# Three instead of two unit pairs of an octet cross by DMA, with the word copies shared by two queues

## The edit

Pairs 0, 1 and 2 of each of octets 3 to 6 cross by DMA: 24 units where there were 16. The landing area has three slots where it had two, in one buffer that also holds the early tiles which lay there before. SyncE copies the low words, GpSimd's queue the high words (`fetch`). `ring` has five rows. GpSimd's order is rearranged around the new copies and joins, the loads of the edges are spread over that order, and the scratch for descriptors that GpSimd's queue uses is 4096 bytes.

```diff
-RING = 4
+RING = 5
-CROSSED_FIRST, CROSSED_END, CROSSED_PAIRS = 24, 56, (0, 2)
+CROSSED = (24, 26, 28, 32, 34, 36, 40, 42, 44, 48, 50, 52)
+SLOTS = 3
...
-    return CROSSED_FIRST <= t < CROSSED_END and t % OCT // 2 in CROSSED_PAIRS
+    return t - t % 2 in CROSSED
...
-        xT_sb = sb("xT_sb", [P, QUARTERS, DC, QUARTER])
+        crossing = sb("crossing", [P, 2, SLOTS * N])
+        xT_sb = crossing[:, 0, 0:QUARTERS * DC * QUARTER].rearrange("p (i c n) -> p i c n", i=QUARTERS, c=DC)
...
-        k_parts1 = sb("k_parts1", [P, 2, N], F32R)
+        k_parts1 = crossing[:, 1, 0:2 * N].bitcast(F32R).rearrange("p (a n) -> p a n", a=2)
...
+        def gather_word(eng, t, word, landed):
+            slot = slot_of(t)
+            for unit in (t, t + 1):
+                eng.wait_ge(crossed[unit % RING], crossings(unit) * 16)
+            if pair_of(t) >= SLOTS:
+                eng.wait_ge(joined, 2 * (pair_of(t) - SLOTS + 1))
+            for part in range(2):
+                eng.dma_start(words[part * BLOCK:(part + 1) * BLOCK, slot, word, :, :, :], halves[word:P:2, slot, part * KEYS:(part + 1) * KEYS, :, :]).then_inc(landed[slot], 16)
...
             def cross(t):
-                slot = pair_of(t) % 2
+                slot = slot_of(t)
                 sp.wait_ge(probs_made, t + 1)
-                if pair_of(t) >= 2:
-                    sp.wait_ge(gathered[slot], pair_of(t) // 2 * 64)
+                if slot_uses(t) > 1:
+                    sp.wait_ge(gathered[slot], (slot_uses(t) - 1) * 32)
+                    sp.wait_ge(fetched[slot], (slot_uses(t) - 1) * 32)
...
             def gather_words(t):
-                for part in range(2):
-                    for word in range(2):
-                        sp.dma_start(words[...], halves[...]).then_inc(gathered[slot], 16)
+                gather_word(sp, t, 0, gathered)
...
+            def fetch(o, i):
+                if i < len(crossed_pairs(o)):
+                    gather_word(pool, crossed_pairs(o)[i], 1, fetched)
...
-            for p in range(PAIRS):
-                if p < PAIRS - 1:
-                    find_edges(2 * p + 2)
-                    guard_cols(2 * p + 2)
-                scale_bias(p)
-                if p < PAIRS - 1:
-                    join(2 * p + 3, 0)
-                deviation(p)
-                if p < PAIRS - 1:
-                    join(2 * p + 3, 1)
-                    find_edges(2 * p + 3)
-                    guard_cols(2 * p + 3)
-                bias_x1(p)
-                if p < PAIRS - 2:
-                    for i in range(len(CROSSED_PAIRS)):
-                        join(2 * p + 4, i)
-                if p == 1:
-                    pool.wait_ge(scored, UNITS - OCT)
-                    for t in range(NT):
-                        pool.dma_start(edges[t], adjT[t * P:(t + 1) * P, :]).then_inc(edges_in[t], 16)
+            fetch(2, 0)
+            join(2, 0)
+            find_edges(2)
+            for p in range(PAIRS - 1):
+                odd, even = 2 * p + 3, 2 * p + 4
+                fetch(odd, 0)
+                guard_cols(2 * p + 2)
+                scale_bias(p)
+                fetch(odd, 1)
+                join(odd, 0)
+                fetch(odd, 2)
+                if odd == OCTETS - 1:
+                    load_edges(range(1, 4))
+                find_edges(odd)
+                join(odd, 1)
+                deviation(p)
+                join(odd, 2)
+                if odd == OCTETS - 1:
+                    load_edges(range(4, NT))
+                if even < OCTETS:
+                    fetch(even, 0)
+                guard_cols(odd)
+                bias_x1(p)
+                if even < OCTETS:
+                    fetch(even, 1)
+                    join(even, 0)
+                    fetch(even, 2)
+                    find_edges(even)
+                    join(even, 1)
+                    join(even, 2)
+                if even == OCTETS - 2:
+                    pool.wait_ge(scored, UNITS - OCT)
+                    load_edges(range(1))
+            scale_bias(PAIRS - 1)
+            deviation(PAIRS - 1)
+            bias_x1(PAIRS - 1)
...
-    nc = bacc.Bacc("TRN2", target_bir_lowering=False, num_devices=1)
+    nc = bacc.Bacc("TRN2", target_bir_lowering=False, num_devices=1, dynamic_dma_scratch_size=4096)
```

More of the change, by code:

```diff
@@ L215, in gnn_layers, with slot_of, slot_uses @@
         mlp_banks = [banks[place("mlp", t)[0]] for t in range(NT)]
-        halves = xT_sb[:, :, :, :].rearrange("p i c n -> p (i c n)").bitcast(U16).rearrange("p (s m u n) -> p s m u n", s=2, m=2 * KEYS, u=2)
-        words = k_parts1[:, :, :].rearrange("p a n -> p (a n)").bitcast(U16).rearrange("p (s w k u n) -> p s w k u n", s=2, w=2, k=KEYS, u=2)
+        halves = crossing[:, 0, :].bitcast(U16).rearrange("p (s m u n) -> p s m u n", s=SLOTS, m=2 * KEYS, u=2)
+        words = crossing[:, 1, :].bitcast(U16).rearrange("p (s w k u n) -> p s w k u n", s=SLOTS, w=2, k=KEYS, u=2)
         v_late = wqk_sb[:, :, :, :, :].rearrange("p g w c n -> p (g w c n)").rearrange("p (k g n) -> p k g n", k=KEYS, g=G)
         def pair_of(t):
-            return (t - CROSSED_FIRST) // OCT * len(CROSSED_PAIRS) + CROSSED_PAIRS.index(t % OCT // 2)
-        def crossed_pairs(o):
-            return [t for t in range(OCT * o, OCT * (o + 1), 2) if is_crossed(t)]
+            return CROSSED.index(t - t % 2)
+        def slot_of(t):
+            return pair_of(t) % SLOTS
+        def slot_uses(t):
+            return pair_of(t) // SLOTS + 1
+        def crossed_pairs(o):
+            return [t for t in CROSSED if t // OCT == o]
+        def gather_word(eng, t, word, landed):
[6 more added lines that the diff above has]
+                eng.dma_start(words[part * BLOCK:(part + 1) * BLOCK, slot, word, :, :, :], halves[word:P:2, slot, part * KEYS:(part + 1) * KEYS, :, :]).then_inc(landed[slot], 16)
         def turned_place(t, half):
@@ L265, in gnn_layers @@
         q_made, q_hi_made, q_lo_made = sem("q_made"), sem("q_hi_made"), sem("q_lo_made")
-        crossed, gathered = [sem(f"crossed{r}") for r in range(RING)], [sem(f"gathered{s}") for s in range(2)]
+        crossed, gathered = [sem(f"crossed{r}") for r in range(RING)], [sem(f"gathered{s}") for s in range(SLOTS)]
+        fetched = [sem(f"fetched{s}") for s in range(SLOTS)]
         joined, v_moved = sem("joined"), sem("v_moved")
@@ L370, in cross @@
             def cross(t):
-                slot = pair_of(t) % 2
+                slot = slot_of(t)
                 sp.wait_ge(probs_made, t + 1)
-                if pair_of(t) >= 2:
-                    sp.wait_ge(gathered[slot], pair_of(t) // 2 * 64)
+                if slot_uses(t) > 1:
+                    sp.wait_ge(gathered[slot], (slot_uses(t) - 1) * 32)
+                    sp.wait_ge(fetched[slot], (slot_uses(t) - 1) * 32)
                 sp.dma_start_transpose(halves[:, slot, :, t % 2, :], ring[:, t % RING, HALF:N].bitcast(U16)).then_inc(crossed[t % RING], 16)
             def gather_words(t):
[L380 to L384, removed]
-                for part in range(2):
-                    for word in range(2):
-                        sp.dma_start(words[part * BLOCK:(part + 1) * BLOCK, slot, word, :, :, :], halves[word:P:2, slot, part * KEYS:(part + 1) * KEYS, :, :]).then_inc(gathered[slot], 16)
+                gather_word(sp, t, 0, gathered)
             for h in range(HG):
@@ L396, in _ @@
                                  v_rows[odd * BLOCK:(odd + 1) * BLOCK, KEYS + 2 * part:KEYS + 2 * part + 2, :, :]).then_inc(v_moved, 16)
[L397 to L405, removed]
+            for t in CROSSED:
+                cross(t)
+                if t - 2 in CROSSED:
+                    gather_words(t - 2)
+                cross(t + 1)
+                if t + 2 not in CROSSED:
+                    gather_words(t)
             for first, end in LAST_GROUPS:
@@ L485, in join @@
                 t = crossed_pairs(o)[i]
-                slot = pair_of(t) % 2
-                pool.wait_ge(gathered[slot], (pair_of(t) // 2 + 1) * 64)
+                pool.wait_ge(gathered[slot_of(t)], slot_uses(t) * 32)
+                pool.wait_ge(fetched[slot_of(t)], slot_uses(t) * 32)
                 for u in range(2):
@@ L490, in join, with load_edges @@
                     pool.tensor_copy(turned_place(t + u, 1).bitcast(U16).rearrange("p k (n w) -> p k n w", w=2),
-                                     words[:, slot, :, :, u, :].rearrange("p w k n -> p k n w")).then_inc(joined, 1)
+                                     words[:, slot_of(t), :, :, u, :].rearrange("p w k n -> p k n w")).then_inc(joined, 1)
+            def load_edges(tiles):
+                for t in tiles:
+                    pool.dma_start(edges[t], adjT[t * P:(t + 1) * P, :]).then_inc(edges_in[t], 16)
             for o in range(2):
@@ L975, in multiply @@
                 if first == NT // 2 and crossed_pairs(o):
-                    pe.wait_ge(v_moved, 4 * 16)
+                    if o == CROSSED[0] // OCT:
```

(1 more changed line is left out.)

## The computation

```python
def _L0_gnn_ref(h, adj, Wq, bq, Wk, bk, Wv, bv, Wo, bo):      # 8 heads of 32
    q = split_heads(h @ Wq.T + bq); k = split_heads(h @ Wk.T + bk); v = split_heads(h @ Wv.T + bv)
    scores = jnp.einsum('bhqd,bhkd->bhqk', q, k) * scale
    scores = jnp.where((adj == 0)[None, None, :, :], -jnp.inf, scores)
    attn = jax.nn.softmax(scores, axis=-1)
    out = jnp.einsum('bhqk,bhkd->bhqd', attn, v)
    return out.transpose(0, 2, 1, 3).reshape(b, n, D_MODEL) @ Wo.T + bo

def _L1_gnn_ref(x, adj, W, b):
    mi = jnp.einsum('bkd,od->bko', x, W[:, :Din]); mj = jnp.einsum('bkd,od->bko', x, W[:, Din:])
    a = adj.astype(x.dtype)
    return a.sum(axis=1)[None, :, None] * (mi + b) + jnp.einsum('ij,bjo->bio', a, mj)

x = _layernorm(x + _L0_gnn_ref(x, adj, ...))     # x is (8, 1024, 256)
x = _layernorm(x + _L1_gnn_ref(x, adj, ...))
```

## Baseline

| what | value |
|---|---|
| time, median of 3 runs | 202.75 us (201.52 to 204.99) |
| profiled execution | 202.0 us, its span 200.1 us |
| TensorE matmul busy | 187.1 us (94%) |
| ScalarE busy | 144.3 us (72%) |
| VectorE busy | 140.4 us (70%) |
| GpSimd busy | 79.3 us (40%) |
| transposes by DMA | 16, from issue to landing 3.2 us |
| `probsT` evictions by VectorE | 38, 687 ns each |

### Profiler output for the unedited kernel

The page is one execution under the profiler, slowest core; times in us unless marked ns, Lnnn a source line. Parts: engine busy times, 40 slices in busy tenths (PEclk is TensorE's granted clock), DMA queues, the critical chain, the costliest instruction groups (busy, mean ns, idle before and its releaser), DMA issues. The chain is left out here.

```text
span 200.1 us, 4103 instructions; the slowest of 8 cores (198.5 to 200.1 us)
## 1 busy us (share of the span) xinstructions
PE 187.1 (94%) x1488; PEld 140.6 (70%) x1488; DVE 140.4 (70%) x287; ACT 144.3 (72%) x268; POOL 79.3 (40%) x127
## 2 busy tenths in 40 slices
PE   8799899999999999999999999999999989999970
PEld 8666687866676775856676675667667765899970
DVE  0056775898998899598978759998775850352683
ACT  2145589998998999989988597988859791112452
POOL 1255763949200290073462406455258424330000
PEclk9999999999999999999999999999999999999995
DMA  4989799989899705357394668369716992000023
GB/s 75 277 147 240 169 177 273 224 230 266 131 266 240 194 6 105 109 106 157 59 198 115 76 86 157 107 131 174 85 33 164 285 306 90 0 0 0 5 105 105
DMA packets 29251, 28.38 MB, mean 142 GB/s; under 512 B 19664, under 2 KB 21648, under 8 KB 29104
## 3 DMA queue, kind: packets, MB, share of 16 engines
q1 hardware_dynamic: 24400, 17.05, 37.6%
q0 software_dynamic: 3968, 10.16, 22.5%
q10 hardware_dynamic: 864, 0.92, 1.7%
HBM read 12.52 MB, written 1.05 MB: 68 GB/s over the span
## 5 line engine op out<-in xcount | busy, mean ns | idle before, releaser
L744 DVE CUSTOM_DVE_ANT_0 ring<-scores,mask 128x1024 f32<-128x1024 f32 x64 | 77.0, 1211 | 5.2 <-PE scores L1006 5.1
L615 ACT ACTIVATE ring<-ring,low 128x1024 f32<-128x1024 f32 x64 | 73.4, 1147 | 6.0 <-DVE low L744 5.9
L993 PE MATMUL bank<-ident,ring 128*128 128x128 f32 x448 | 68.4, 277 | 2.9 <-ACT probsT L600 2.3
L993 PEld LDWEIGHTS bank<-ident,ring 128*128 128x128 f32 x448 | 51.7, 140 | 24.1 <-issue 12.4
L1006 PE MATMUL scores<-k_stack,q_stack 128*128 128x512 f32 x128 | 55.8, 465 | 1.3 <-DMA k_stack<-parts 0.9
L600 ACT ACTIVATE probsT<-bank 128x512 f32<-128x512 f32 x64 | 37.8, 591 | 8.6 <-PE bank L993 7.3
L981 PE MATMUL pv<-probsT,v_rows 128*32 128x256 f32 x448 | 34.0, 385 | 0.1
L768 DVE COPY probsT<-bank 128x512 f32<-128x512 f32 x38 | 26.1, 687 | 7.5 <-PE bank L993 7.1
L1006 PEld LDWEIGHTS scores<-k_stack,q_stack 128*128 128x128 f32 x128 | 22.7, 190 | 2.8 <-DVE low L744 2.3
L490 POOL COPY probsT<-k_parts 128x1024 uint16<-128x1024 uint16 x16 | 18.3, 1172 | 12.8 <-DMA k_parts<-xT_sb 12.8
L981 PEld LDWEIGHTS pv<-probsT,v_rows 128*32 128x32 f32 x448 | 13.4, 109 | 10.7 <-issue 4.9
(11 more groups left out here) (101 smaller groups left out, 238.7 us busy)
## 6 DMA issues: line engine op xcount, KB each, us to landing
k_parts<-xT_sb SPq DMA_DIRECT2D x32, 128.0 KB, 3.0
q_stack<-adjT_dram POOLq DMA_DIRECT2D x4, 512.0 KB, 7.7
k_stack<-adjT_dram POOLq DMA_DIRECT2D x4, 512.0 KB, 12.6
mask<-adj_dram POOLq DMA_DIRECT2D x6, 256.0 KB, 8.1
k_stack<-k_parts SPq DMA_DIRECT2D x8, 128.0 KB, 4.9
k_stack<-k_parts POOLq DMA_DIRECT2D x8, 128.0 KB, 4.4
rows<-x_dram SPq DMA_DIRECT2D x1, 1024.0 KB, 13.2
xT_sb<-xT_dram SPq DMA_DIRECT2D x3, 256.0 KB, 6.5
```

Of the source, the lines that this page charges most:

```text
L615: act.activation(ring[:, e % RING, :], ring[:, e % RING, :], ACT.Exp, bias=low[:, e:e + 1], scale=-1.0, accum_out=sums[:, e // OCT % 2, e ...
L744: nc.vector.tensor_tensor_reduce(ring[:, e % RING, :], scores[:, e % 2, :], mask[:, query_tile(e), :], -SCALE, 3e38, ALU.add, ALU.min, low ...
L993: mm = nc.tensor.transpose(banks[bank][:, c * P:(c + 1) * P], ring[:, t % RING, k * P:(k + 1) * P], ident[:, :])
```

## A guess before measuring

TensorE was taken to bound the crossed octets: 3.5 to 5.3 us off its chain, less a quarter to a third for ScalarE, leaves about 3 us, 202.75 - 3 = 199.7 us, range 196.5 to 204.0.

## Measured

Run time went up by 3.9%.

The changed kernel takes 210.57 us (median of 4 runs, 209.5 to 211.6), the kernel before 203.56 us in the same comparison; the ratio is 1.0394, 95% interval 1.0343 to 1.0445. The profiled execution took 209.54 us with a span of 207.7 us. It is slower by 7 us at the medians and by 8 us by the ratio, where 3 us less had been forecast. A core's span is the time from its first instruction to its last; the median over the cores of all four runs was 206.7 us with the change, and 199.3 to 200.0 us for the kernel before in the experiments.

The account below looks back on a forecast made before the run.

Parts of the forecast that it names:

- TensorE bounds the stretch, and the removed half-units are worth 0.44 to 0.66 us each: Octets 3 to 6: TensorE sets the pace, so taking eight half-units from it saves 3.5 to 5.3 us.
- What is added lies beside it: Octets 3 to 6: eight more transposes by DMA, four gathered pairs and eight 1.17 us GpSimd joins lie beside TensorE's chain.
- The last pair has the same deadline as before: Each octet's last crossed pair is unchanged, so its join's deadline is too; a fifth ring row gives crossings one unit more.
- The rival: DMA share 0.87 to 1.02, late crossings and joins; TensorE waits about 1.5 us in four octets: about 206 us; slower 0.13.
- The term that was taken off in advance: Crossed octets: ScalarE, with 16.4 to 16.9 us of work, is waited for more often; a quarter to a third off the gain.

## Review

### Why the prediction was wrong

**The main cause.** The third crossed pair overfills the path that runs beside TensorE: transposes by DMA (crossings) and copies on SyncE's queue, copies and joins on GpSimd. With that pair alone undone, and everything else of the change kept, the ratio to the kernel before was 1.008 instead of 1.039. The overfull path reaches TensorE by two waits. The crossings are late, so that VectorE waits for ring rows, 4.2 us in all: SyncE issues them behind copies that wait for earlier landings, and they land 4.4 us after their issue at the median (3.2 us before), up to 6.5 us. And GpSimd, which runs one fixed order, makes the deviation of the first norm behind a copy that waits for the octet's last crossing and behind a join: at 98.44 us instead of 93.69, 5.4 us after its input. TensorE then stood still for 3.4 us, and for 2.5 us two octets later. About 1.6 us of the 3.4 us are not the lateness itself: VectorE's two normalisations, which use the deviation, took 2.38 us beside the third join, and 0.72 us with the deviation made ahead of the third copy.

**TensorE bounds the stretch, and the removed half-units are worth 0.44 to 0.66 us each: right, and not kept.** In the first crossed octet, where no norm is due, the stretch shrank by 1.3 us (17.3 to 16.0 us). In the octets with the norm TensorE was idle for 5.4 of 19.6 us and for 4.0 of 18.0 us, where it had been idle for 0.6 us in each.

**"What is added lies beside it": the step that failed.** The prediction put the added transposes, copies and joins at nothing, as work beside TensorE, and took GpSimd's busy share, 9.8 of 18 us, as room for more. Room in a share is not room in an order. Adding waits for crossings inside GpSimd's order (it stood idle for 25.3 us before its copies, while its idle time before the joins fell by 10.6 us only) put a copy that waits for two crossings, and a join, ahead of a 0.72 us operation that TensorE needs. With that operation moved ahead of the third copy the median fell from 210.57 to 207.67 us, the ratio from 1.039 to 1.021.

**The last pair has the same deadline as before: right for its join, blind to its start.** The prediction reasoned that the last pair of an octet had been crossed before too, and that a fifth ring row gives each crossing one unit more. But now the crossings of one more pair stand ahead of it on SyncE, and the copy of that pair's words stands between its own two crossings. The octet's last crossing went out at 89.87 us, behind a copy that waited for a 6.13 us transpose. With both crossings of a pair issued ahead of that copy the ratio was 1.025; with that and the earlier deviation together it was 1.055, no better than the change, and TensorE waited up to 5.7 us for a join. The fifth ring row was not enough.

**The rival was named, with too small a chance.** The prediction gave crossings that land late, from a DMA share of 0.87 to 1.02, as the way to about 206 us, and called slower by over 2% a chance of 0.13. The share came out at 0.91 to 0.99 in three of the four octets. TensorE waited by way of the norm and of VectorE, though, and hardly for the joins that were named. Nor is the time on the DMA engines what the loss needs. With all copies on SyncE's queue the transposes landed in 3.2 us again, at a share of 0.64 to 0.78 in the same three octets of the profiled core, and the median core span (from a core's first instruction to its last) was still 206.5 us, against 206.7 us with the change: VectorE waited 9.9 us for crossings that SyncE issued late. With each transpose cut to half of its columns, the other half left out, it still took 4.0 us to land. Halved transposes and the earlier deviation together brought the median core span to 201.6 us, against 199.3 us before; either edit alone left 203.5 or 204.3 us. Why a transpose of half the size lands hardly sooner at the median stays open, and so does how the loss divides between late issue and late landing.

**What the idle time cost beyond itself.** After the 3.4 us stall the granted clock fell. Busy time by stretch, after (the length, TensorE's busy time; the clock is the last number but two):

```profile
98.00:102.00 4.00, 0.63 (x4) 0.22 (x3) 3.38 (x4) 1.06 (x3) 4.00 (x5) 1.00 1.06 194
102.00:104.00 2.00, 2.00 (x14) 1.23 (x18) 2.00 (x5) 1.07 (x2) 0.74 (x2) 0.88 0.79 225
104.00:106.00 2.00, 2.00 (x18) 0.88 (x11) 1.29 (x5) 2.00 (x5) 1.62 (x3) 0.50 1.20 167
106.00:108.00 2.00, 2.00 (x10) 1.76 (x10) 0.67 (x1) 1.60 (x4) 0.42 (x1) 0.77 1.60 77
```

At 0.50, the lower level of 1.2 GHz, a value product took up to 0.64 us, against a median of 0.38 us. By these rows the lower clock took about 1.7 us of TensorE's work, and about as much after the second stall (the granted clock was 0.53, 0.50, 0.50 and 0.76 from 141 to 145 us), 3.4 us in all: an estimate, from the missing share of the clock times the length. Over the span the mean clock of this core was 0.979 of full, against 0.989 on the profiled core before. With the deviation made ahead of the third copy, no single wait of TensorE from 84 to 145 us was above 1.3 us, and the granted clock from 70 to 150 us was 1.00 on all eight cores.

**The term that was taken off in advance did not come to be tested.** The prediction took a quarter to a third off the gain for ScalarE as the next bound. In the octets with the norm that was never reached, since ScalarE itself stood waiting for VectorE (12.9 us over the whole span, 5.9 us before). The smaller descriptor scratch, of which the prediction says nothing, did nothing visible to the start: the second octet's reciprocals began at 68.68 us after and 68.89 us before.

### What to carry to other kernels

A helper that is busy half of the time has room only where its order has room: before work is added to a helper, write down what it waits for and which later instruction of that order somebody else needs. Put short operations that the critical engine needs ahead of blocking waits. And when offloading runs through several queues in turn, count the latency of the whole round trip per unit against the period of a unit, since each copy that waits on a landing holds back every transfer queued behind it.

### What the hardware showed that was not expected

- A transpose by DMA of half the columns took 4.0 us to land at the median against 4.4 us for the whole, with three pairs an octet in both. The whole one took 3.1 us with two pairs an octet, and 3.2 us with three pairs when every copy was on SyncE's queue and none on GpSimd's.
- A mask instruction of VectorE that takes 0.42 us took 2.01 us (96.75 us in the trace after) while a pair of GpSimd's joins ran from 96.22 to 98.47 us. The Trainium skill, page "SBUF — State Buffer", section "Who interferes with whom", says that VectorE and GpSimd share one pair of ports which one instruction holds to its end, in VectorE's two-port modes; this row agrees with it. There VectorE would have waited anyway. Its two normalisations of 128 x 256 did not have that slack: they took 2.38 to 2.50 us together on all eight cores when a join ran beside them, and 0.72 to 0.73 us on all eight cores when the deviation was made earlier, with TensorE waiting for them in both. A sum by mean durations does not see this.
- On seven of eight cores a stall of 3.4 to 3.5 us on TensorE was followed by some microseconds at the lower clock, which began between 1 us before the restart and 2 us after it; on one core the clock stayed full. A later stall of 2.5 to 2.6 us was followed by it on four of five cores, and one of 1.7 us on two of three. With the deviation made earlier no wait in these octets was above 1.3 us, and the clock stayed full there on all eight cores. So a wait can cost more than its own length.
